# Experts attention: a new order of the events of a chunk, and a new place for the inverse sums

### Which function is being tuned?

```python
rw = _gating(hidden_states, sim_matrix, gates)            # weights of 16 experts, per token
q = einsum('bte,bted->btd', rw, einsum('btc,ecd->bted', hidden_states, q_proj))   # k and v alike, width 64
scores = einsum('bqd,bkd->bqk', q, k) * scale             # causal
attn = einsum('bqk,bkd->bqd', softmax(scores, axis=-1), v)
mixed = attn[:, :, None, :] * rw[..., None]
return einsum('bted,edc->btc', mixed, o_proj)             # x = x + 0.5 * this
```

### What does the change do?

- The events of a chunk are no longer merged from two lists by their cost. Scores and values are spread over the whole planned length of the chunk, outputs of the chunk before from 4.5 us of it on, the transposes of the next at 0.8 us (10.7 us in the last chunk of a row), and its maxima from 5 us after the transposes to 4.5 us before the end. VectorE's part of the transposes gets an event of its own, `low`.
- The first chunk's transposes and maxima run between the last four tiles of the projection. Shared banks are now 0 and 1, scores take 6 and 7.
- The expert weights are split once for all tiles on GpSimd, and no longer divided by the sums. The inverse sums, halved, are multiplied in by the final addition, one instruction to a tile. So `rw` stands at the start of the chunk, and `sum` just ahead of the last output product.
- The negated maxima come into rows by one product of 128 columns instead of four transposes: four rows, each masked to its own tile by VectorE, and four rows of ones on the other side (`q_max`, `k_one` have 68 partitions for 65).
- ScalarE copies the attended values first and the sums last.

```diff
+def spaced(events, start, end):
+    total, done, out = sum(PE_COST[e[0]] for e in events), 0.0, []
+    for e in events:
+        out.append((start + (end - start) * done / total, e))
+        done += PE_COST[e[0]]
+    return out
 def outputs(c):
-    events = [("sum", c, 0), ("rw", c, 0)]
+    events = []
...
-    return events
+    return events[:-2] + [("sum", c, 0)] + events[-2:]
+EARLY = [("prep", 0, 0), ("low", 0, 0)] + maxima(0) + [("nm", 0, 0), ("prep", 1, 0), ("low", 1, 0)]
 def schedule():
...
-        first = 8 if (c + 1) % PER_ROW == 0 else 3
...
-        order += main[:first] + merge(main[first:], side)
+        placed = spaced(main, 0.0, total) + spaced(out, OUT_FROM, total) + [(0.0, ("rw", c, 0))]
+        if not last:
+            after_prep = PREP_ROW_END if row_end else PREP_AT
+            start = after_prep + MAX_FROM if c else 0.0
+            end = max(total - MAX_UNTIL, start + 1.0)
+            placed += spaced(late, start, end) + [(max(total - NM_FROM, end), ("nm", c + 1, 0))]
+            placed += [] if c == 0 else [(after_prep, ("prep", c + 1, 0)), (after_prep + LOW_FROM, ("low", c + 1, 0))]
+        order += [e for _, e in sorted(placed, key=lambda p: p[0])]
...
-SHARED_BANKS = (6, 7)
+SHARED_BANKS = (0, 1)
...
+                pool.wait_ge(sem("gates_ready", s), REP[s] + 1)
+                high = rw_s[:, :, 0:E]
+                own.did(nc.gpsimd.tensor_copy(high.bitcast(F32R), gate[:, :, :]))
+                own.settle()
+                nc.gpsimd.tensor_tensor(rw_s[:, :, 2 * E:3 * E], gate[:, :, :], high, ALU.subtract).then_inc(sem("rw_ready", s), 1)
...
-                    for t in range(CT):
-                        last = nc.tensor.transpose(bank(shared_bank(("nm", c, n)))[0:HD + 1, t * P:(t + 1) * P], neg_max[:, c % 2, t, 0:HD + 1], ident[:, :])
-                    last.then_inc(sem("nmt_done", s), 1)
+                    nc.tensor.matmul(bank(shared_bank(("nm", c, n)))[0:CT, 0:P], neg_max[:, c % 2, :], ident[:, :], start=True, stop=True).then_inc(sem("nmt_done", s), 1)
...
+                project(CHUNKS - 1, 1, 0)
+                prep(0, 0)
+                project(CHUNKS - 1, 1, 1)
+                project(CHUNKS - 1, 1, 2)
+                maximum(0, 0)
+                maximum(0, 1)
+                project(CHUNKS - 1, 1, 3)
+                maximum(0, 2)
+                maximum(0, 3)
+                negated(0, 0)
+                prep(1, 0)
...
                 def add(c, n):
+                    own.settle()
                     dve.wait_ge(sem("og_done", s), nth(s, ("og", c, E // 2 - 1)))
-                    add_to_x(s, c, c % 2, bank(5), 0.5)
+                    for t in range(CT):
+                        x = X[:, CT * c + t, :]
+                        last = v.scalar_tensor_tensor(x, bank(5)[:, t * D:(t + 1) * D], inv_sum[:, c % 2, t:t + 1], x, ALU.mult, ALU.add)
```

More of the change, by code:

```diff
@@ L81, in counted, with attention @@
     return REP[s] * CHUNKS, REP[s] * TILES
-PE_COST = {"prep": 0.9, "max": 0.23, "nm": 0.9, "st": 0.46, "pv": 0.85, "sum": 0.2, "rw": 0.9, "bc": 0.23, "og": 0.87}
+PE_COST = {"prep": 0.9, "low": 0.0, "max": 0.23, "nm": 0.22, "st": 0.46, "pv": 0.86, "sum": 0.9, "rw": 0.9, "bc": 0.23, "og": 0.87}
 PV_LAG = 2
 BC_AHEAD = 2
[L89 to L99, removed]
+OUT_FROM = 4.5
+PREP_AT = 0.8
+PREP_ROW_END = 10.7
+LOW_FROM = 2.7
+MAX_FROM = 5.0
+MAX_UNTIL = 4.5
+NM_FROM = 3.0
+def spaced(events, start, end):
[4 more added lines that the diff above has]
+    return out
+def attention(c):
+    events = []
+    for k in range(key_tiles(c) + PV_LAG):
+        events += [("st", c, k)] if k < key_tiles(c) else []
+        events += [("pv", c, k - PV_LAG)] if k >= PV_LAG else []
+    return events
 def outputs(c):
-    events = [("sum", c, 0), ("rw", c, 0)]
+    events = []
     for g in range(E // 2 + BC_AHEAD):
@@ L107, in outputs @@
         events += [("og", c, g - BC_AHEAD)] if g >= BC_AHEAD else []
-    return events
+    return events[:-2] + [("sum", c, 0)] + events[-2:]
 def maxima(c):
-    return [("max", c, u) for u in range(unit_count(c))] + [("nm", c, 0)]
+    return [("max", c, u) for u in range(unit_count(c))]
+EARLY = [("prep", 0, 0), ("low", 0, 0)] + maxima(0) + [("nm", 0, 0), ("prep", 1, 0), ("low", 1, 0)]
 def schedule():
-    order = [("prep", 0, 0)] + maxima(0) + [("prep", 1, 0)]
+    order = list(EARLY)
     for c in range(CHUNKS):
[L119 to L126, removed]
-        first = 8 if (c + 1) % PER_ROW == 0 else 3
[L128 to L133, removed]
-        order += main[:first] + merge(main[first:], side)
+        last = c + 1 == CHUNKS
+        main, out, late = attention(c), outputs(c - 1) if c else [], [] if last else maxima(c + 1)
+        total = sum(PE_COST[e[0]] for e in main + out + late) + 2.0
+        row_end = (c + 1) % PER_ROW == 0
+        placed = spaced(main, 0.0, total) + spaced(out, OUT_FROM, total) + [(0.0, ("rw", c, 0))]
[6 more added lines that the diff above has]
+        order += [e for _, e in sorted(placed, key=lambda p: p[0])]
     order += outputs(CHUNKS - 1)
@@ L313, in program @@
         q_two = sb("q_two", [P, 2, CHUNK], F32R)
-        q_max = sb("q_max", [HD + 1, 2, CHUNK], F32R)
+        q_max = sb("q_max", [HD + CT, 2, CHUNK], F32R)
         k_two = sb("k_two", [P, T], F32R)
-        k_one = sb("k_one", [HD + 1, T], F32R)
+        k_one = sb("k_one", [HD + CT, T], F32R)
         p_t = sb("p_t", [P, PT_RING, CHUNK])
@@ L319, in program @@
         top = sb("top", [P, CT])
-        neg_max = sb("neg_max", [P, 2, CT, SIDE])
-        inv_sum = sb("inv_sum", [P, CT])
+        neg_max = sb("neg_max", [P, 2, CT])
+        inv_sum = sb("inv_sum", [P, 2, CT])
         sum_s = sb("sum_s", [HD + 1, 2, CHUNK])
@@ L324, in program @@
         mx_s = sb("mx_s", [P, RING, CHUNK])
-        rw_f = sb("rw_f", [P, CT, E])
-        rw_s = sb("rw_s", [P, 2, CT, 4 * E])
+        rw_s = sb("rw_s", [P, TILES, 4 * E])
         rw_t = sb("rw_t", [P, 2, CHUNK], F32R)
@@ L442, in experts @@
                 own.settle()
-                for tile, value in ((rw_s[:, :, :, :], 0.0), (rw_t[4 * E:P, :, :].bitcast(F32), 0.0), (neg_max[:, :, :, :], 0.0), (k_one[HD:HD + 1, :].bitcast(F32), 1.0), (qkv[:, :, QKV:VONE], 1.0)):
+                for tile, value in ((rw_s[:, :, :], 0.0), (rw_t[4 * E:P, :, :].bitcast(F32), 0.0), (k_one[HD:HD + CT, :].bitcast(F32), 1.0), (qkv[:, :, QKV:VONE], 1.0)):
                     own.did(nc.gpsimd.memset(tile, value))
@@ L739, in experts @@
                 main(CHUNKS - 2, 0, True)
-                main(CHUNKS - 1, 1, False)
-                pe.wait_ge(sem("qkv_done", s), after(N0 + TILES - 1))
                 def shared_left(event):
@@ L762, in prep @@
                     shared_left(("prep", c, n))
+                    pe.wait_ge(sem("qkv_done", s), after(N0 + CT * (c + 1) - 1))
                     for t in range(CT):
@@ L795, in scores @@
                         pe.wait_ge(sem("qm_ready", s), nth(s, ("nm", c, 0)))
+                    if c == 0 and k == 0:
+                        pe.wait_ge(sem("qkv_done", s), after(N0 + TILES - 1))
                     if nth(s, ("st", c, k)) > 2:
@@ L799, in scores @@
                     diagonal = k >= CT * (c % PER_ROW)
-                    dst = bank(PLACE["st", c, k] % 2)
+                    dst = bank(6 + PLACE["st", c, k] % 2)
                     keys = slice(k * P, (k + 1) * P)
@@ L818, in sums @@
                 def sums(c, n):
-                    pe.wait_ge(sem("att_ready", s), ATT * (C0 + c) + 1)
+                    pe.wait_ge(sem("att_ready", s), ATT * (C0 + c + 1))
                     shared_left(("sum", c, n))
@@ L827, in weights @@
                 def weights(c, n):
-                    pe.wait_ge(sem("rw_ready", s), nth(s, ("rw", c, n)))
+                    pe.wait_ge(sem("rw_ready", s), REP[s] + 1)
                     shared_left(("rw", c, n))
                     for t in range(CT):
-                        last = nc.tensor.transpose(bank(shared_bank(("rw", c, n)))[0:4 * E, t * P:(t + 1) * P], rw_s[:, c % 2, t, :], ident[:, :])
+                        last = nc.tensor.transpose(bank(shared_bank(("rw", c, n)))[0:4 * E, t * P:(t + 1) * P], rw_s[:, CT * c + t, :], ident[:, :])
                     last.then_inc(sem("rwt_done", s), 1)
@@ L851, in project_out @@
                     last.then_inc(sem("og_done", s), 1)
-                for kind, c, n in ORDER:
-                    if kind != "add":
+                pe.wait_ge(sem("xt_lo", s), after(C0 + CHUNKS - 1))
+                pe.wait_ge(sem("lg_copied", s), after(C0 + CHUNKS - 1))
+                project(CHUNKS - 1, 1, 0)
[9 more added lines that the diff above has]
+                prep(1, 0)
+                for kind, c, n in ORDER[len(EARLY):]:
+                    if kind not in ("low", "add"):
                         {"prep": prep, "max": maximum, "nm": negated, "st": scores, "pv": values, "sum": sums, "rw": weights,
@@ L1102, in products, with prep @@
```

(84 more changed lines are left out.)

### Where does the old version spend its time?

One profiled execution on the slowest core, in us unless ns is written; L12 is line 12 of the kernel. 1 busy time (PEld: TensorE's weight loads), 2 busy tenths in 40 slices (PEclk: granted clock), 3 DMA queues, 4 the chain that ended last, 5 costly groups with the idle time before them and its releaser, 6 DMA issues.

```text
span 1356.8 us, 18935 instructions
## 1 busy us (share of the span) xinstructions
PE 1063.0 (78%) x5250; PEld 802.7 (59%) x5250; DVE 866.6 (64%) x2538; ACT 476.2 (35%) x985; POOL 393.8 (29%) x436
## 2 busy tenths in 40 slices
PE   2458665478698899589878986759989778988895
PEld 1235433346587889356556664448889745566565
DVE  4878766778788698354355336869788745335522
ACT  2224281134244344323333323424444433322330
POOL 3515633116556465000000006636556400000000
PEclk9758975659899899699989997969999889988998
DMA  5000000000000000000000000000000000000002
GB/s 191 0 0 0 1 0 0 0 0 1 0 1 1 1 1 1 0 0 1 1 0 1 0 1 1 0 0 1 1 1 1 1 1 1 1 0 0 1 1 62
DMA packets 6336, 9.49 MB, mean 7 GB/s; under 512 B 624, under 2 KB 4720, under 8 KB 6000
## 3 DMA queue, kind: packets, MB, share of 16 engines
q1 hardware_dynamic: 6256, 8.58, 1.9%
HBM read 6.48 MB, written 2.10 MB: 6 GB/s over the span
## 4 chain that ended last, share of the span: by engine, by line
issue 26%; PE 24%; DVE 5%; POOL 2%; ACT 2%; DVEq 0%; POOLq 0%; ACTq 0%
PE PS L716 6%; PE PS L814 5%; PE PS L848 4%; PE PS L778 2%; DVE acc L1600 1%; PE PS L840 1%; PE PS L802 1%; PE PS L803 1%; PE PS L698 1%; POOL X L490 1%; POOL xn L487 1%; POOL xn L484 1%; PE PS L823 1%; PE PS L832 0%; PE PS L764 0%
## 5 line engine op out<-in xcount | busy, mean ns | idle before, releaser
L716 PE MATMUL PS<-wqkv_h,xt_h 128*128 128x384 f32 x512 | 187.2, 366 | 22.4 <-DVE acc L1596 11.0
L1101 ACT ACTIVATE prod<-PS,gate_s 128x192 f32<-128x192 f32 x384 | 140.8, 419 | 176.5 <-PE PS L716 174.1
L1600 DVE SCALAR_TENSOR_TENSOR acc<-PS,gate_s,acc 128x192 f32<-128x192 f32 x512 | 183.1, 405 | 8.4 <-PE PS L716 7.9
L716 PE MATMUL PS<-wqkv_l,xt_h 128*128 128x384 f32 x512 | 176.6, 345 | 0.0
L716 PE MATMUL PS<-wqkv_h,xt_l 128*128 128x384 f32 x512 | 176.6, 345 | 0.0
L1143 ACT ACTIVATE p_t<-PS 128x512 f32<-128x512 f32 (+3 forms) x160 | 83.8, 533 | 192.7 <-PE PS L805 100.5
L814 PE MATMUL PS<-p_t,qkv 128*65 128x512 f32 (+3 forms) x320 | 149.6, 552 | 0.0
L848 PEld LDWEIGHTS PS<-late,mx_s 128*128 128x128 f32 x1024 | 134.4, 196 | 15.8 <-issue 9.6
L1648 DVE TENSOR_REDUCE row_max<-PS 128x1 f32<-128x512 f32 (+3 forms) x160 | 93.6, 606 | 74.8 <-PE PS L781 37.0
L1678 DVE TENSOR_TENSOR mx_s<-PS,att_t 128x512 f32<-128x512 f32 x128 | 87.0, 687 | 83.9 <-PE PS L840 83.5
L848 PE MATMUL PS<-late,mx_s 128*128 128x128 f32 x1024 | 137.0, 280 | 0.0
(11 more groups left out here) (264 smaller groups left out, 2044.8 us busy)
## 6 DMA issues: line engine op xcount, KB each, us to landing
out_dram<-X SPq DMA_DIRECT2D x1, 2048.0 KB, 8.7
raw<-wqkv_dram SPq DMA_DIRECT2D x1, 1536.0 KB, 6.5
late<-late_dram SPq DMA_DIRECT2D x1, 1088.0 KB, 8.7
raw<-split_dram SPq DMA_DIRECT2D x1, 896.0 KB, 8.8
early<-early_dram SPq DMA_DIRECT2D x1, 745.5 KB, 4.4
w_gx<-w_in_dram SPq DMA_DIRECT2D x8, 1.0 KB, 4.0
w_ga<-w_a_dram SPq DMA_DIRECT2D x8, 1.0 KB, 2.3
X<-x_dram SPq DMA_DIRECT2D x2, 0.5 KB, 9.9
```

What stands on the lines that cost most here:

```text
L716: last = nc.tensor.matmul(bank(4 + g % RING)[:, 0:2 * QKV], x_part[:, par, tok], w_part[:, cols], start=(m == 0), stop=(m == 2))
L1101: nc.scalar.activation(prod[:, t % 2, 2 * m + h, :], bank(4 + g % RING)[:, h * QKV:(h + 1) * QKV], ACT.Copy, scale=gate_s[:, par, t, e:e + ...
L1600: last = v.scalar_tensor_tensor(acc[:, q, h, :], y, weight, acc[:, q, h, :], ALU.mult, ALU.add)
```

### What were the times without the change?

| What | Number |
|---|---|
| Time, median of 3 runs (lowest, highest) | 1361.95 us (1360.3, 1363.26) |
| The profiled execution: its own time, its span | 1358.65 us, 1356.8 us |
| TensorE (PE) busy | 1063.0 us, 78% |
| VectorE (DVE), ScalarE (ACT), GpSimd (POOL) busy | 866.6 us (64%), 476.2 us (35%), 393.8 us (29%) |
| PE busy, 545 to 770 us (attention of the first expert stage) | 192 of 225 us |
| Granted clock of PE, 545 to 560, 560 to 590, 590 to 770 us | 0.51, 0.79, 0.91 to 1.00 |
| Granted clock of PE, 1320 to 1357 us (end of the second stage) | 0.82 |

### What happened to the run time?

New time over old: 0.9556, so faster.

The changed kernel takes 1299.45 us (median of 4 runs, 1296.14 to 1303.64), the kernel before 1361.36 us: a ratio of 0.9556, with a 95% interval of 0.9529 to 0.9583, or 62 us less. The prediction was 1318 us, with a range of 1296 to 1341.

What follows compares the result with a forecast made beforehand. TensorE's own waits, and the low clock behind them, were taken to bound attention in both expert stages. Savings of 24 us a stage, 48 us for two, less 4 us, gave 1362 - 44 = 1318 us, range 1296 to 1341.

Steps and rivals of the forecast that it cites:

- The start: Last projection product to first score product: most of the chain moves inside the last four projection tiles; 6 us a stage.
- The chunk starts: TensorE's waits for key copies, probabilities and negated maxima: half expected to stay, 12 us saved a stage.
- a way to a lower time: Whole kernel: both clocks and waits may fall further than the forecast time, to about 1295 us.
- The single product: Negated maxima at chunk starts: one product for four transposes saves about 3 us more a stage.
- The end of the stage: Last value product to first multiply: without the sums in this chain 3 us are saved, and less low clock.
- The stage's bounds: Attention part, read from 545 to 770 us: TensorE busy in 192 of 225 us, its own waits setting the end.
- The 4 us taken off: Deducted from the 48 us for two stages, for the longer final addition and the gate split on GpSimd.
- The rival way to a slower kernel: Transposes ahead of exponentials hold a shared bank; 14 chunk starts each stall 4 us longer, about 1370 us; slower: chance 0.05.

### Why was the prediction right, and the saving larger by 18 us?

**The main cause.** TensorE waits far less at the chunk starts, and runs less at the low clock behind these waits. Before, the first maximum of the next chunk stood directly behind that chunk's transposes, or one or two events (a score, a value product) later. It began 3.2 us behind their end in every chunk, the round trip through ScalarE's four copies of them, and TensorE stood still for 1.9 to 3.2 us of it, 18.8 us in the first stage. Behind four of these seven waits TensorE fell to 1.2 GHz; two others lay in low clock that had begun before them, and behind one the clock stayed. Now 5 us of planned work stand between. With two constants of the order put back (the maxima 1 us of planned work behind the transposes for 5, VectorE's part 0.5 us for 2.7) the kernel took 1341.81 us for 1299.45, and the wait was back at 20.5 us. That is 42 us of the 62. In chunks 1 to 7 of a stage that run had 11 us more without a product, and the same products took 8 us longer, with 27.3 us of low clock for 6.8: the wait is somewhat more than half of the price, the clock the rest. It is a net price: the waits for the bank and the probabilities came to 12.3 us in the changed kernel and to 2.3 us in that run.

**The start: right.** The forecast put the first score product 5.4 us behind the end of the last projection product and expected 6 us a stage, net of 1 us for the copies put into the projection. In the trace this stretch fell from 12.35 and 11.85 us to 3.39, and the copies cost 2.0 us in the last four projection tiles (17.15 to 19.16 us): 6.9 and 6.4 us a stage. With the first chunk put behind the projection again the kernel took 1310.1 us, 10.6 us more.

**The chunk starts: right in the mechanism, too small by some 9 us a stage.** The forecast was that half of the waits for key copies, probabilities and negated maxima would stay, 12 us saved a stage, and 3 us more for one product in place of four transposes. The waits behaved as said: these three made 27.3 us in the first stage before; after, probabilities, the bank that the transposes hold, and negated maxima make 14.5 us. But chunks 1 to 7 became 23.6 and 24.0 us shorter, not 15. In the first stage TensorE stood without a product there for 26.2 us before and 12.4 after, 13.8 us less, near the forecast; its products took 202.7 us before and 193.0 after, 9.7 us less, for which the sum had only the 3 us of the single product. What it lacked is a term for the clock, which the forecast names at its start, beside the stage's end and as a way to a lower time, but gives no price of its own. Low clock in these chunks fell from 23.9 and 27.3 us to 6.8 us in each stage. A product of 512 columns took 0.63 us at that clock for 0.39 us, so work taken out of the low clock gives back over a third of its time. That the clock has a price apart from the waits was also shown in the kernel before: with eleven products that nobody reads put into each wait, and its first maxima no sooner, it took 1350.46 us for 1361.66. The measured time lies 3 us inside the lower end of the range, which the forecast had put there in case clock and waits fell further.

**The single product: not seen in the times.** Forecast at 3 us a stage. With the four transposes back the kernel took 1297.87 us, no more than without; the trace of that run shows 2.8 and 2.1 us a stage, in part low clock (3.4 us more in each).

**The end of the stage: half as much.** Forecast at 3 us. The first multiply now comes 1.71 us behind the last value product, for 4.88 us before, so the chain did become 3 us shorter. But the stretch to the last output product fell by only 1.7 us in the first stage and 3.4 in the second, where 3.4 and 6.8 us of low clock went too. Part went to a new wait: VectorE does the longer final addition of the chunk before (1.11 us for 0.68, then 0.87 us of statistics) between its multiplies, and the first output product waits 1.22 us for it. With the sums put back ahead of the weights the end was 1.7 us longer, chunks 1 to 7 2.9 us shorter, and the kernel as fast, 1297.9 us: the place of the inverse sums in the order is not where the time came from.

**The stage's bounds: misread.** The prediction took the attention of the first stage to end at 770 us. It ends at 812 us (first stage, before); the wait rows were read up to 766 us. Little was lost, since the wait for the key copies comes to 18.8 us up to 812 us too.

**The 4 us taken off** for the final addition and the gate split: the trace shows 1.2 us of wait for the addition and 0.5 us for GpSimd's split in each stage, 3.4 us for both.

**The rival way to a slower kernel** was that transposes ahead of the exponentials would stall each chunk start 4 us longer. Both stalls that it names exist, 5.4 us for the bank and 6.9 us for the probabilities (5.8 us before), but together they are smaller than the 18.8 us for the key copies that went away.

**What stays open.** Of the 72.5 us that attention lost, the traces give 40.9 to the distance between transposes and maxima, 17.8 to the start and 4.9 to the single product, each as what came back when it alone was undone; the sums' place gave none. The other 9 us or so were not taken apart (among them VectorE's weights, which are now made once by GpSimd); the parts need not add up either, since each shifts where the clock falls.

A busy share did not show any of this. TensorE's went from 78% to 80% while the kernel became 62 us shorter, and in the kernel with the products that nobody reads it rose to 81% with nothing useful done. The Trainium skill (Trainium Kernel Development and Optimization, Performance Expectations) calls matmul busy time a bad metric for the distance from the roofline, because matmuls are pipelined. The runs here agree that it misleads, but show another reason, that a product at the low clock counts as busy for longer (0.63 us for 0.39).

### What carries over to other kernels?

Where every engine follows a fixed order, measure the round trip of every product that other engines must copy before TensorE can go on (3.2 us here), and put that much independent work between it and its first reader; here two constants of the order were worth 42 us. Price a wait of TensorE as the wait plus what the low clock behind it adds to the products, both read from the trace (11 and 8 us a stage here). Chains that other work already covers, such as those of the sums and the maxima here, gained nothing that the times show from being moved or shortened.

### What did the runs show of the hardware?

In the first stage of the kernel before, four waits of 2.70 to 3.17 us at chunk starts were followed by a stretch at 1.2 GHz within 1 us of their end (0.39 us a product ahead of the one of 2.71 us, 0.63 us soon behind it); one of 1.86 us was not. The length of a wait alone does not settle it: in the first stage of the kernel after, the same wait for the probabilities, 1.69 us in chunk 2 and 1.70 us in chunk 6, was followed by low clock in chunk 6 only, and the second stage repeats this. What decides between the two is not shown here. Low clock also came and went in code that was not changed: the first 28 projection tiles of a stage took between 150.9 and 159.8 us over sixteen stages, the longest with 26.0 us of low clock in it, the shortest with 10.9 us.
